# A LayerNorm, attention and expert kernel: the loads of its token tiles are spread over two DMA queues and the first projections are reordered

## What was changed

Tiles 4 to 15 are loaded on GpSimd's queue, right behind the weights of head 1, and no longer on SyncE's queue. Tile 3 is issued only when the first half of head 0's weights has landed. TensorE turns tiles 0 and 1, projects tile 0, turns tile 2, projects tile 1, turns tile 3, and then projects tiles 2 and 3. The statistics, norms and transposes of tiles 4 to 15 take other steps, and the root of a tile moves to the step of its norm.

```diff
@@ -70,15 +70,15 @@
 STEPS_UNIT = 12
 STEPS_LAST = 12
 
-LN_STEPS = {(1, 2): (4, 0), (1, 3): (4, 1), (1, 5): (5, 0), (1, 6): (5, 1),
-            (1, 9): (6, 0), (1, 10): (6, 1), (2, 1): (7, 0), (2, 2): (7, 1)}
-X_STATS = {(0, 11): 4, (1, 3): 5, (1, 6): 6, (1, 9): 7,
-           (2, 2): 8, (2, 5): 9, (2, 9): 10, (3, 0): 11, (3, 5): 12,
-           (4, 0): 13, (4, 5): 14, (5, 0): 15}
-X_NORM = {(1, 0): 4, (1, 4): 5, (1, 7): 6, (1, 11): 7,
-          (2, 3): 8, (2, 6): 9, (2, 10): 10, (3, 2): 11, (3, 7): 12,
-          (4, 2): 13, (4, 7): 14, (5, 2): 15}
+LN_STEPS = {(1, 6): (4, 0), (1, 7): (4, 1), (1, 10): (5, 0), (1, 11): (5, 1),
+            (2, 1): (6, 0), (2, 2): (6, 1), (2, 3): (7, 0)}
+X_STATS = {(1, 3): 4, (1, 7): 5, (1, 11): 6, (2, 2): 7,
+           (2, 5): 8, (2, 7): 9, (3, 0): 10, (3, 3): 11,
+           (4, 1): 12, (4, 4): 13, (5, 1): 14, (5, 4): 15}
+X_NORM = {(1, 4): 4, (1, 8): 5, (2, 0): 6, (2, 3): 7,
+          (2, 6): 8, (2, 8): 9, (3, 1): 10, (3, 4): 11,
+          (4, 2): 12, (4, 5): 13, (5, 2): 14, (5, 5): 15}
 
 
 def x_tiles_of(i):
@@ -214,7 +214,9 @@
 
 
         ld_const = sem("ld_const")
         ld_x = [sem("ld_x%d" % s) for s in range(4)]
+        ld_y = [sem("ld_y%d" % s) for s in range(4)]
 
         ld_w = [[sem("ld_wa0"), sem("ld_wa1")], [sem("ld_wb0"), sem("ld_wb1")]]
         ld_wo = [sem("ld_wo%d" % q) for q in range(4)]
@@ -313,16 +315,17 @@
 
             return 16 * (n // 2 + 1)
 
+        def load_x(e, t):
+            if t >= 4:
+                e.wait_ge(xn_done, 2 * (t - 3))
+            e.dma_start(out=xstage[t % 4],
+                        in_=x_in[128 * t:128 * t + 128, :],
+                        max_dma_last_dim=2048
+                        ).then_inc(ld_x[t] if t < 4 else ld_y[t % 4], 16)
 
         def sp_program(e):
-            def load_x(t):
-                if t >= 4:
-                    e.wait_ge(xn_done, 2 * (t - 3))
-                e.dma_start(out=xstage[t % 4],
-                            in_=x_in[128 * t:128 * t + 128, :],
-                            max_dma_last_dim=2048).then_inc(ld_x[t % 4], 16)
             def turn_tokens(t):
                 b, o = t // 4, 128 * (t % 4)
                 e.wait_ge(xn_done, 2 * t + 2)
@@ -384,11 +387,12 @@
                             ).then_inc(st_out[t % 2], 16)
 
             e.dma_start(out=cbuf[:], in_=consts_t.ap()).then_inc(ld_const, 16)
-            for t in range(8):
-                if t == 4:
-                    e.wait_ge(ld_w[0][1], 16)
-                load_x(t)
+            for t in range(4):
+                if t == 3:
+                    e.wait_ge(ld_w[0][0], 16)
+                load_x(e, t)
             for i in range(NU + 1):
                 if i >= 1:
                     turn_v(i - 1)
@@ -402,8 +406,6 @@
                 for t in x_tiles_of(i):
                     if t >= PE_TILES:
                         turn_tokens(t)
-                    if t + 4 < NT:
-                        load_x(t + 4)
             turn_att(NU - 1)
             for q in range(3, 2 * NT - 1):
                 load_xr(q)
@@ -441,6 +443,9 @@
                         in_=wqkv[h, 1024 * hh:1024 * hh + 1024, :]
                         .rearrange("(x p) f -> p x f", p=128)
                     ).then_inc(ld_w[hh][p], 16)
+                if h == 1:
+                    for t in range(4, NT):
+                        load_x(e, t)
 
 
             for q in range(4):
@@ -550,6 +555,8 @@
 
                 if k in (0, 1):
                     e.wait_ge(xt_copied, 11 + k)
+                if k == 4:
+                    token_transposes(15)
                 if k in (4, 5):
                     e.wait_ge(xt_copied, 11 + k)
                 cs = range(4 * (k - 8), 4 * (k - 8) + 4) if k >= 8 else \
@@ -616,15 +623,16 @@
                                 start=(c == 0), stop=(c == 15))
 
             e.wait_ge(ld_const, 16)
-            for g in range(6):
+            for g in range(4):
                 token_transposes(g)
             for i in range(NU + 1):
                 for k in range(steps(i)):
                     if i == 0:
                         project_first(k)
-                        if k == 5:
-                            token_transposes(6)
-                            token_transposes(7)
+                        if k in (2, 5):
+                            t = 2 + k // 3
+                            token_transposes(2 * t)
+                            token_transposes(2 * t + 1)
                     elif i == 2:
                         project_third(k)
                     elif i < NU:
@@ -754,7 +762,10 @@
 
         def dve_program(e):
             def x_statistics(t):
-                e.wait_ge(ld_x[t % 4], 16 * (t // 4 + 1))
+                if t < 4:
+                    e.wait_ge(ld_x[t], 16)
+                else:
+                    e.wait_ge(ld_y[t % 4], 16 * (t // 4))
                 for f in range(4):
                     ins = e.bn_stats(bn(t % 2, f),
                                      xstage[t % 4][:, 512 * f:512 * f + 512])
@@ -1033,13 +1044,15 @@
                 copy_tokens(2 * t + 1)
             for i in range(NU + 1):
                 for k in range(steps(i)):
+                    if (i, k) == (2, 4):
+                        copy_tokens(15)
+                    if (i, k) in X_NORM:
+                        x_root(X_NORM[i, k])
                     for j in scores_at(i, k):
                         exponential(i - 1, j)
                     if (i, k) in LN_STEPS:
                         t, f = LN_STEPS[i, k]
                         copy_tokens(2 * t + f)
-                    if (i, k) in X_STATS:
-                        x_root(X_STATS[i, k])
 
             def o_root(t):
                 s = 2 + t % 2
```

## The computation

```python
x = x + _layernorm(_L0_attn_ref(_layernorm(x, axis=-1), L0_attn_w_qkv, L0_attn_w_out), axis=-1)
x = x + _layernorm(_L0_ffn_ref(_layernorm(x, axis=-1), ...), axis=-1)
```

## The kernel as it stood

| what | value |
|---|---|
| median of 3 runs | 1453.19 us (1452.49 to 1633.61) |
| profiled execution, its own time | 1451.87 us |
| its span on the slowest core | 1450.3 us |
| spans of the 8 cores | 1444.8 to 1450.3 us |
| TensorE (PE) busy | 1387.2 us, 96% |
| VectorE (DVE) busy | 626.8 us, 43% |
| ScalarE (ACT) busy | 509.0 us, 35% |
| GpSimd (POOL) busy | 50.6 us, 3% |
| mean DMA traffic | 86 GB/s |

### Profiler output for the unedited kernel

One profiled execution on the slowest core, in us unless ns is written; L12 is line 12 of the kernel. 1 busy time (PEld: TensorE's weight loads), 2 busy tenths in 40 slices (PEclk: granted clock), 3 DMA queues, 4 the chain that ended last, 5 costly groups with the idle time before them and its releaser, 6 DMA issues.

```text
span 1450.3 us, 25936 instructions; the slowest of 8 cores (1444.8 to 1450.3 us)
## 1 busy us (share of the span) xinstructions
PE 1387.2 (96%) x8417; PEld 725.6 (50%) x8576; DVE 626.8 (43%) x1555; ACT 509.0 (35%) x883; POOL 50.6 (3%) x65
## 2 busy tenths in 40 slices
PE   3779999999999999999999999999999999999997
PEld 3544555555555555555555554554444444444443
DVE  4785333233333333333333333324454447566664
ACT  2424533534435344335345342452121222122222
POOL 1000000000000000000000001001000000000000
PEclk9999999999999999999999999999999999999999
DMA  9994814324135044154142246869942263233332
GB/s 192 233 214 72 102 24 59 45 44 59 25 58 67 16 66 59 23 66 56 27 59 42 44 63 88 113 113 173 187 105 78 88 103 88 88 102 116 89 95 95
DMA packets 188304, 124.48 MB, mean 86 GB/s; under 512 B 123664, under 2 KB 173456, under 8 KB 186256
## 3 DMA queue, kind: packets, MB, share of 16 engines
q1 hardware_dynamic: 135488, 79.79, 24.2%
q0 software_dynamic: 52688, 43.03, 21.8%
HBM read 119.67 MB, written 16.78 MB: 94 GB/s over the span
## 4 chain that ended last, share of the span: by engine, by line
PE 91%; DMA 3%; DVE 3%; issue 2%; ACT 1%; SPq 0%; DVEq 0%; POOL 0%; ACTq 0%; POOLq 0%
PE PS L516 41%; PE PS L701 15%; PE PS L611 15%; PE PS L597 8%; PE PS L578 8%; DMA R<-wqkv 2%; DVE sst L759 1%; DMA R<-R 1%; PE PS L712 1%; PE PS L724 1%; PE PS L536 1%; DVE R L775 1%; SPq L329 0%; PE PS L494 0%; ACT R L1026 0%
## 5 line engine op out<-in xcount | busy, mean ns | idle before, releaser
L516 PE MATMUL PS<-R 128*128 128x512 bf16 x2867 | 722.8, 380 | 4.6 <-issue 0.3
L1026 ACT ACTIVATE R<-PS,cbuf 128x512 bf16<-128x512 f32 (+3 forms) x640 | 383.4, 622 | 490.7 <-PE PS L578 481.3
L516 PEld LDWEIGHTS PS<-R 128*128 128x128 bf16 x2976 | 280.0, 98 | 280.5 <-issue 2.1
L701 PE MATMUL PS<-R 128*128 128x512 bf16 x998 | 226.5, 379 | 1.1
L611 PE MATMUL PS<-R 128*128 128x512 bf16 x1002 | 221.8, 379 | 1.9 <-DVE R L799 0.7
L578 PE MATMUL PS<-R 128*128 128x384 bf16 (+2 forms) x639 | 201.8, 348 | 2.4 <-ACT R L1026 1.5
L597 PE MATMUL PS<-R 128*128 128x129 bf16 x2176 | 165.4, 220 | 12.0 <-DMA R<-R 5.4
L597 PEld LDWEIGHTS PS<-R 128*128 128x128 bf16 x2176 | 141.8, 98 | 68.6 <-issue 16.7
L611 PEld LDWEIGHTS PS<-R 128*128 128x128 bf16 x1024 | 99.8, 98 | 119.6 <-issue 1.4
L701 PEld LDWEIGHTS PS<-R 128*128 128x128 bf16 x1024 | 98.9, 98 | 115.0
L807 DVE TENSOR_TENSOR R<-R,cbuf 128x128 bf16<-128x128 bf16 x256 | 56.4, 221 | 196.3 <-ACT R L1026 193.0
(11 more groups left out here) (57 smaller groups left out, 482.7 us busy)
## 6 DMA issues: line engine op xcount, KB each, us to landing
R<-wqkv POOLq DMA_DIRECT2D x32, 768.0 KB, 14.4
R<-x SPq DMA_DIRECT2D x16, 1024.0 KB, 7.6
R<-x SPq DMA_DIRECT2D x32, 512.0 KB, 5.1
out<-R SPq DMA_DIRECT2D x15, 1024.0 KB, 3.9
R<-w_out POOLq DMA_DIRECT2D x16, 512.0 KB, 13.3
R<-weightT POOLq DMA_DIRECT2D x8, 1024.0 KB, 39.7
R<-R SPq DMA_TRANSPOSE x152, 3.4
out<-R SPq DMA_DIRECT2D x4, 256.0 KB, 2.3
```

Source lines behind the costliest of these rows:

```text
L516: ins = e.matmul(to, wbf[:, w:w + 128], R1[:, x:x + 512], start=(c == 0), stop=(c == 15))
L701: e.matmul(to, x2T[t % 2][:, 128 * c:128 * c + 128], wT[:, 2048 * c + 512 * f:2048 * c + 512 * f + 512], start=(c == 0), stop=False)
L1026: e.activation(slot(x)[:, o:512], bank(score_bank(x))[:, o:512], AF.Exp, bias=EBIAS, scale=1.0).then_inc(exp_done)
```

## Measured

New time over old: 1.0197, so slower.

| | before | after |
|---|---|---|
| median of 6 runs | 1452.84 us | 1485.83 us (1475.08 to 1725.36) |
| ratio, 95% interval | | 1.0197 (1.0146 to 1.0248) |
| profiled execution | 1451.87 us | 1475.08 us |
| spans of its cores | 1444.8 to 1450.3 us | 1466.5 to 1473.5 us |
| median span of a core | 1449.4 us | 1472.2 us |

The change costs about 2%. The usual core is such a median over cores. Every core is longer, the fastest as well.

The account below looks back on a forecast made before the run. The prediction took TensorE, busy 96% of the span, to set the time. About 2 us saved in unit 0 plus 2 us in unit 1 gave about 4 us off, for 1449.3 us, range 1444.5 to 1455.5.

Parts of the forecast that it names:

- TensorE is 96% busy, and what the first 110 us lose goes through to the end: Whole span: TensorE sets the time, busy 96%; savings or losses in the first 110 us reach the end almost whole.
- The weights of head 0 land 2 to 4 us earlier when tile 3 is held, and unit 0 ends 2 us earlier: Idle 15 to 31 us: holding tile 3 takes 2 to 4 us off head 0's weights; unit 0 ends some 2 us earlier.
- Tile 3 was taken to land up to 2 us later: Unit 0: tile 3 lands up to 2 us later and still needs statistics, root and norm, so 2 us gained, not 4.
- TensorE has more to do before it needs tile 4, so some 2 us of its idling between 44 and 68 us go away, and the chain of statistics and norms stays as it is: Unit 1: tile 4's transposes come four steps later; 6.9 us idle shrinks by about 2 us; per-tile statistics and norm chain stays.
- Of the waits at 82 and 100 us about as much stays as goes: TensorE's waits of 2.62 and 3.33 us at 82 and 100 us: about as much expected to stay as to go.
- Strongest way to the slower side: Tile 4 lands late behind head 1, VectorE blocks, later tiles slip, unit 2 starts some 4 us later: 1457 us; no separate chance.

## Afterwards

### Why the prediction was wrong: it priced the loads, and the steps and the second queue set the time

The forecast was 1449.3 us, 4 us faster; the changed kernel is 2% slower (ratio 1.0197, interval 1.0146 to 1.0248). The main cause is the new places of the statistics and norms: put alone into the kernel before, with all loads as they were, they lengthen the usual core from 1449.4 to 1465.7 us, 16 of the 23 us that the whole change costs it (1472.2). The title names only queues and projections, and the forecast put what the new steps cost VectorE at nothing. The second cause is that the loads of tiles 8 to 15 left the queue of the DMA transposes: moved alone, they make the kernel 0.84% slower (1468.17 us, interval 0.57 to 1.10%). With both undone and the rest of the change left in, the kernel takes the time of before (1456.1 us, ratio 1.0008).

- *TensorE is 96% busy, and what the first 110 us lose goes through to the end.* The first and the last part are right: the weights of head 2, issued once unit 6 is projected, slip from 150.1 to 174.7 us, and 23.2 us of these 24.6 are in the span. But the change acts for longer than 110 us: 14.4 us of them are lost at 96 us, the rest up to 175.
- *The weights of head 0 land 2 to 4 us earlier when tile 3 is held, and unit 0 ends 2 us earlier.* The weights came 4.5 us earlier, but the gain was given back: TensorE went on at 26.5 and not 31.0 us, then waited 4.41 us for tile 3, whose statistics started at 33.43 and not 28.09 us, and the granted clock fell to 0.74 in that stretch. On the profiled cores unit 1 starts at 46.9 and not 44.1 us; at the median of the eight cores it starts at 43.5 and not 44.1, so the 2 us did not come, and 2.8 us are not lost everywhere. Tile 3 was taken to land up to 2 us later, and its statistics were 5.3 us later. On the time this weighs little: with the old steps and tiles 8 to 15 on their old queue, the held tile and the new order give 1456.1 us (ratio 1.0008, 0.9999 to 1.0018).
- *TensorE has more to do before it needs tile 4, so some 2 us of its idling between 44 and 68 us go away, and the chain of statistics and norms stays as it is.* This is the step that failed, in its second half. The idling in that stretch did shrink from 6.9 to 4.9 us, in part because products at the lower clock keep TensorE busy for longer, and of the 2.8 us of unit 1's start 1.4 were made up at 68.40 us. But the transposes of tiles 6 and 7 were now still to come, and the loss lies behind 68 us. The forecast looked at when TensorE needs a tile and at when the load lands, and put at nothing where the statistics of tiles 5 to 15 now stand in VectorE's order. No statistics from tile 4 on waited for a load. Those of tile 6 came at 67.7 us, behind three attention norms (before at 57.2, ahead of them), so that TensorE waited 3.00 and 1.14 us for the norms of tiles 6 and 7; VectorE in turn waited 5.60 us for the q of unit 2, which TensorE projected only then, and began tile 8 at 84.8 and not 69.7 us. Tiles 8 and 9, two steps apart, then held up an attention norm for which TensorE waited 6.90 us; with tiles 4 to 7 alone back at their old steps this wait stayed at 6.9 us, and with all tiles back it was 2.6 at most, so it comes from the steps of tiles 8 to 15, of which 8 and 9 stand ahead of this norm. VectorE, busy for 23.4 of the 27 us from 68 to 95 before, was the scarce engine of this stretch; the change left it 17.7 us of work there and the rest for later.
- *Of the waits at 82 and 100 us about as much stays as goes.* Wrong on both: they went from 2.62 to 6.90 and from 3.33 to 6.24 us. The second is not the same wait: before, products of an attention block waited for a DMA transpose, and after, a projection waits for that of tile 11, which took 9.22 us. With the steps back and the loads still on the other queue, the transposes took 6.7 to 9.3 us at the median of a core, against 4.4 to 5.6 before, and on one core TensorE waited 11.57 us for a transpose of v in the same queue; the kernel took 1469.15 us. With tiles 8 to 15 loaded behind the transposes again it took 1456.1 us.
- *Strongest way to the slower side: tile 4 lands late behind head 1 and VectorE blocks on it, for 1457 us.* The blocked VectorE was right in kind; the cause was its own order and not the landing, and the usual core lost 23 us to the whole change and not 4.
- *Not in the forecast: some waits are paid twice,* since behind them TensorE runs at the lower of its two clocks for a while. After the 6.90 us four products of 512 columns took 1.91 us, later 1.03; after the 3.33 us of the kernel before they took 1.03 at once. From 68 to 130 us the granted clock is 0.80 to 0.86, where before it was 1.00 in three stretches of four and 0.77 in one. The Trainium skill, "TensorE: Matmul & The Clock Gate", Part 1, gives 1.2 GHz as the clock when idle or cold and 2.4 GHz as that when busy. The trace agrees with two levels, by these durations.

The parts do not add up as single numbers on the slowest core. In the changed kernel the second cause is on every core: TensorE waits 5.0 to 7.8 us for a DMA transpose, against 1.3 to 3.9 with the new steps alone. In the kernel before it falls on single cores: moving tiles 8 to 15 alone lengthens the usual core there by 3.2 us (1450.1 to 1453.3), while the slowest of its profile spans 1473.8 us. Why one core waits 18.42 us for a transpose and another not at all stays open, and so does whether any second queue would do the same: only GpSimd's was tried.

### What to carry to other kernels

In a program where engines take instructions in a fixed order, moving work later is priced on the engine that does it: look whether that engine has pauses there, and what stands ahead of the new place. Here the loads that were put on another queue left not only their place in the first queue but also the order that kept them apart from the transposes; look at the time to landing of the small transfers next to them. Read the spans of all cores: a median core 3 us longer went here with a kernel 0.84% longer, 12 us.

### What the hardware showed

The transposes of token tiles landed after 4.2 to 4.4 us at best; beside loads of 1 MB on GpSimd's queue single ones took 24.1, 26.4 and 29.1 us, on some cores and not on others of the same run (9.2 us at most on core 0, where core 7 had 29.1). In the changed kernel itself the longest took 11.9 us. By the profile's count the two queues moved 250 and 3855 bytes a packet on average. The Trainium skill, "DMA: Bandwidth & Descriptors", section "Queues, rings and completion order", says that each DMA engine takes turns between its queues a packet at a time, and in "Issuing engines are not separate DMA queues" that transfers started by different engines interleave on the same 16. The trace agrees with the second: with tiles 8 to 15 alone on GpSimd's queue a transpose issued at 100.70 us took 23.37 us on core 7, and a load issued at 102.96 us, under way with it, took 21.1; from 95 to 130 us the DMA share was 1.21 at 125 GB/s, and 0.66 at 139 GB/s with one queue. No run here shows the turns themselves, and that the packet size is the reason was not tried.
